# FFN blocks: TensorE transposes the gated rows at the head of a step

### Which function is being tuned?

```python
gu = jnp.einsum('th,efh->tef', x, gate_up_weights)        # per expert, F = 352
act = jax.nn.silu(gu[..., :F]) * gu[..., F:]
y = jnp.einsum('tef,te,ehf->th', act, combine, down_weights)
sgu = x @ shared_gate_up.T                                # shared, two halves of 352
sact = jax.nn.silu(sgu[:, :Fs]) * sgu[:, Fs:]
y = y + sact @ shared_down.T
```

### What does the change do?

TensorE transposes block n's gated rows at the head of step n, ahead of the first half of the gate-up product of block n + 1, and no longer behind it. In the expert stage ScalarE copies them ahead of the high parts 0 and 1, and runs SiLU ahead of the high parts 2 and 3. VectorE makes the low half of the transposed rows ahead of the gate-up low part 0, and the gating product ahead of low part 2. The work and the buffers are the same; the shared stages change on TensorE alone.

```diff
--- before.py
+++ after.py
@@ -1378,9 +1378,9 @@
 
             def step(n, u, i, left):
 
+                hidden_transposes(n, u)
                 if left >= 2:
                     gate_up(n + 1, 1 - u, range(KC // 2))
-                hidden_transposes(n, u)
                 if left >= 3:
                     transposes(n + 2, u, i + 1)
                 if left >= 2:
@@ -1445,19 +1445,19 @@
             def step(n, u, i, left):
                 if streamed:
 
+                    hidden_copy(n)
                     if left >= 2:
                         if left == 2:
                             act.wait_ge(next_loaded, 64)
                         e = expert(n + 2)
                         gu_high(n + 2, 0, e)
                         gu_high(n + 2, 1, e)
-                    hidden_copy(n)
                     if left >= 3:
                         rows_copy(n + 2, u)
                     if left >= 2:
+                        silu(n + 1, 1 - u)
                         gu_high(n + 2, 2, e)
                         gu_high(n + 2, 3, e)
-                        silu(n + 1, 1 - u)
                     d_high(n + 1, expert(n + 1))
                 else:
                     hidden_copy(n)
@@ -1535,17 +1535,17 @@
                     dve.tensor_tensor(y[:, u], res[:, u], y_ps[:, u], ALU.add).then_inc(s_y, 1)
 
             def step(n, u, i, left):
+                dve.wait_ge(s_hT, n + 2)
+                dve.tensor_tensor(hT_lo[:], ht_ps[:], hT[:].bitcast(F32), ALU.subtract).then_inc(s_hTl, 1)
                 if streamed and left >= 2:
                     e = expert(n + 2)
                     gu_low(n + 2, 0, e)
-                dve.wait_ge(s_hT, n + 2)
-                dve.tensor_tensor(hT_lo[:], ht_ps[:], hT[:].bitcast(F32), ALU.subtract).then_inc(s_hTl, 1)
                 if left >= 3:
                     rows_low(n + 2, u)
+                if left >= 2:
+                    product(n + 1, 1 - u)
                 if streamed and left >= 2:
                     gu_low(n + 2, 2, e)
-                if left >= 2:
-                    product(n + 1, 1 - u)
                 if streamed:
                     d_low(n + 1, expert(n + 1))
                 result(n, u, i)
```

### What does the profiler show before the change?

How to read it: one execution, slowest core, us unless ns; L and a number is a source line. 1 busy time by engine, 2 the same in 40 slices (tenths; PEclk the granted TensorE clock), 3 DMA queues, 4 the chain that set the end, 5 groups by cost and what they waited for, 6 DMA issues and landing times. The chain is left out here.

```text
span 2093.3 us, 32467 instructions
## 1 busy us (share of the span) xinstructions
PE 1836.7 (88%) x9426; PEld 1567.4 (75%) x9426; DVE 1294.0 (62%) x1896; ACT 848.8 (41%) x1304; POOL 730.3 (35%) x488
## 2 busy tenths in 40 slices
PE   7679999499799998895968999999959889999798
PEld 5457777388688887894646888888748788888798
DVE  2267676533699999453646554555343389999755
ACT  1133322122588887221224232323112178888521
POOL 0033332322355554220006353434242145555322
PEclk9989999699899999997999999999969999999999
DMA  8843451289322321467772313130049812232255
GB/s 287 261 154 144 175 182 64 87 296 321 130 71 70 132 70 65 144 198 277 209 226 81 111 36 111 36 114 25 21 160 315 316 54 70 89 119 74 71 178 174
DMA packets 175678, 299.22 MB, mean 143 GB/s; under 512 B 15234, under 2 KB 67074, under 8 KB 173314
## 3 DMA queue, kind: packets, MB, share of 16 engines
q1 hardware_dynamic: 131458, 248.13, 35.1%
q0 software_dynamic: 10368, 33.56, 5.0%
q10 hardware_dynamic: 33792, 16.78, 2.8%
HBM read 183.86 MB, written 114.56 MB: 143 GB/s over the span
## 5 line engine op out<-in xcount | busy, mean ns | idle before, releaser
L1601 POOL TENSOR_TENSOR m_gu_lo<-m0w_gu,m_gu_hi 128x704 fp32r<-128x704 f32 x80 | 155.1, 1939 | 156.0 <-ACT m_gu_hi L1430 155.9
L1601 POOL TENSOR_TENSOR m_gu_lo<-m1w_gu,m_gu_hi 128x704 fp32r<-128x704 f32 x80 | 154.0, 1925 | 157.5 <-ACT m_gu_hi L1430 157.5
L1430 ACT ACTIVATE m_gu_hi<-m1w_gu 128x704 fp32r (+1 forms) x160 | 126.3, 793 | 31.4 <-PE m1e_gu_ps L99 27.3
L1430 ACT ACTIVATE m_gu_hi<-m0w_gu 128x704 fp32r (+1 forms) x160 | 126.2, 793 | 30.6 <-PE m0e_gu_ps L99 26.1
L1583 POOL DMA_INDIRECT sorted_rows<-m_src,m_slot x64 | 61.9, 968 | 156.6 <-DMA m_src<-xn 133.3
L97 PE MATMUL t_s_ps<-t_a_hi,t_x_hi 128*128 128x512 f32 x256 | 107.5, 420 | 7.5 <-DVE t_z L846 5.4
L1503 DVE TENSOR_TENSOR m_gu_lo<-m0w_gu,m_gu_hi 128x704 fp32r<-128x704 f32 x80 | 106.8, 1335 | 6.9 <-ACT m_gu_hi L1430 6.8
L1503 DVE TENSOR_TENSOR m_gu_lo<-m1w_gu,m_gu_hi 128x704 fp32r<-128x704 f32 x80 | 106.0, 1326 | 7.9 <-ACT m_gu_hi L1430 7.9
L97 PE MATMUL t_q_ps<-t_wq_hi,t_x_hi 128*128 128x512 f32 x256 | 102.7, 401 | 5.8 <-ACT t_qsq L713 4.1
L97 PE MATMUL t_o_ps<-t_v_hi,t_p_hi 128*128 128x512 f32 x256 | 105.3, 411 | 2.3 <-DVE logits L877 1.9
L97 PE MATMUL m1e_gu_ps<-m_gu_hi,m1e_xT 128*128 128x352 f32 x312 | 105.1, 337 | 0.6 <-DVE m_gu_lo L1503 0.6
(11 more groups left out here) (350 smaller groups left out, 5325.0 us busy)
## 6 DMA issues: line engine op xcount, KB each, us to landing
expert_rows<-m_y SPq DMA_DIRECT2D x78, 256.0 KB, 2.0
v<-p_v_st SPq DMA_DIRECT2D x64, 256.0 KB, 4.1
a<-p_a_st ACTq DMA_DIRECT2D x64, 256.0 KB, 5.6
a_raw<-a SPq DMA_DIRECT2D x32, 512.0 KB, 6.4
v_raw<-v SPq DMA_DIRECT2D x32, 512.0 KB, 8.9
m_src<-xn SPq DMA_DIRECT2D x64, 256.0 KB, 4.6
m_res<-x SPq DMA_DIRECT2D x64, 256.0 KB, 6.2
m0w_gu<-in_gu SPq DMA_DIRECT2D x9, 1408.0 KB, 7.9
```

What stands on the lines that cost most here:

```text
L1430: act.activation(gu_hi[:, c], gu_raw(e, c), ACT.Copy).then_inc(s_guhi, 1)
L1601: pool.tensor_tensor(gu_lo[:, c], gu_raw(e, c), gu_hi[:, c].bitcast(F32), ALU.subtract).then_inc(s_gulo[1], 1)
```

### How long did it take before?

| Of the profile | value |
|---|---|
| span of the profiled execution | 2093.3 us |
| TensorE busy | 1836.7 us, 88% |
| VectorE, ScalarE, GpSimd busy | 1294.0, 848.8, 730.3 us |
| expert stage of layer 0, first to last transposition of gated rows | 553.0 to 832.9 us, 39 blocks |
| VectorE in one undisturbed expert step | gate-up low parts 0.87 each (2), hidden low 0.55, rows low 0.68, product 0.51, down low 1.88 (3 parts), result 0.68 us |
| ScalarE in one expert step | gate-up high parts 0.79 each (4), hidden copy 0.47, rows copy 0.59, SiLU 0.45, down high 1.67 us (3 parts) |
| first 128x352 matmul after transposes, and a usual one | 0.41 and 0.32 us |
| shared step of layer 0, second half: product, last down matmul, next gate-up matmul | 903.81 (0.52 long), 904.97, 905.20 us |

### What was expected?

The prediction took VectorE, slowed by GpSimd's splits, to bound the expert steps: 2093 us plus 8 us there and about 5 us for a second TensorE switch in the shared steps gave 2106 us, range 2072 to 2128.

### Faster or slower?

The kernel now needs 0.78% more time.

The changed kernel takes 2109.61 us (median of four runs, 2105.24 to 2114.45), the kernel before 2092.68 us beside it: a ratio of 1.0078, with an interval of 1.0055 to 1.0101, so it is 16.9 us slower. The profiled execution after has a span of 2103.6 us and is the fastest of its runs, the one before (2093.3 us) among the slower of its own; the pair of traces shows 10 us of the 17.

What follows compares the result with a forecast made beforehand.

Steps and rivals of the forecast that it cites:

- a symptom of a full VectorE: Expert steps: TensorE's 45.8 us of waits come from VectorE, busy 47.60 of 50 us, falling behind half a microsecond a step.
- 6.04 us of VectorE's own work: Expert step: VectorE's work when nothing disturbs it, of the table's rows; reordering removes none of it.
- 1.4 us of standing still: Expert step: estimated time the third low part, or the down splits, wait out of GpSimd's 1.72 us.
- low part 2 would wait out most of a GpSimd split: Expert step, new order: the third low part, or the down splits, wait out most of GpSimd's 1.72 us.
- +15 us at full size: Expert steps: 7.4 us a step against 7.24 before, taken as +0.2 us x 76.
- +8 with slack: Expert steps: half of the +15 us, since the early hidden rows give some slack.
- the shared steps would have no new wait: Shared steps: the product is ready 0.9 us before the down product ends, so TensorE has no new wait.
- a second switch from transposes to products: Shared steps: TensorE's extra switch costs 0.09 us (0.41 against 0.32), about +5 us over 60 steps.
- the added contention comes of SiLU and the product going first: Expert steps: with SiLU ahead, VectorE is at the product when GpSimd gets the fourth part; 1.4 us a step estimated.

### Why was the prediction right in its time, and which step of it was wrong?

The forecast was 2106 us, in a range of 2072 to 2128; 2109.6 us was measured. The main cause is that in the expert stage VectorE, not TensorE, sets the pace. So the waits that the change took from TensorE, 25 us, bought nothing: with GpSimd's weight splits (its subtractions for the low parts of the gate-up weights) cut from 704 to 64 columns, VectorE's own low parts took 0.89 us instead of 1.32, and the old order ran in 2044.5 us instead of 2092.7. The 17 us that the new order loses are two costs of like size:

1. VectorE stands still longer for GpSimd: its gate-up low parts went from 1.32 to 1.73 us on average. With GpSimd's splits cut to 64 columns the old and the new order take 2044.5 and 2052.4 us, a gap of 8 us instead of 17, so 9 us go with the splits.
2. TensorE waits in the first step of each of the six calls: with the first steps alone put back in the old order the kernel took 2101.95 us, 7.7 us less.

With both taken away the new order takes 2042.7 us, and nothing of the loss is left. How the 17 us divide is less certain than that. In the traces, one execution each, the two expert calls with their transitions (from the last SiLU of the shared call ahead of them to the first of the one behind) take together 8.7 us more than before the change. With the first steps put back they take 4.1 us more than before the change, and with the splits cut in both orders the new one takes 3.4 us more than the old; so the traces put 4 to 5 us there on the splits. About 3 us of these are TensorE's waits for input rows by DMA (14.1 us in both layers, against 10.9, and 11.8 against 11.4 with the splits cut).

- That TensorE's 45.8 us of waits for the hidden rows were a symptom of a full VectorE: right. They fell to 20.6 us, and the kernel got slower; TensorE's weight loads now stand idle ahead of the hidden transposes instead. For these two groups, in layer 0 from 545 to 840 us, the idle time before them was 32.3 us (down product) and 1.3 us (hidden transposes) before the change, and is now:

```profile
L97 PEld LDWEIGHTS m0e_y_ps<-m_d_hi,m0e_hT 128*128 128x128 f32 x117 | 22.0, 188 | 22.3 <-issue 13.0 <-DVE m0e_hT_lo L1539 5.5
...
L1363 PEld LDWEIGHTS m0e_ht_ps<-all_ident,m0e_hidden 128*128 128x128 f32 x117 | 12.4, 141 | 17.9 <-issue 9.5 <-DVE m0e_hidden L1498 7.9
```

- That the expert step would take 7.4 us, 6.04 us of VectorE's own work and 1.4 us of standing still, against 7.24 before: near in the sum, and in part by luck. That low part 2 would wait out most of a GpSimd split is right; it shares 1.34 us with one on average, and its own time went from 1.32 to 2.06 us. But the parts of the sum are off. With the splits cut VectorE is busy for 5.78 us a step, less than the 6.04 us of durations, as successive instructions overlap a little in the trace; after the change it is busy for 7.37 us, so it stands still for 1.6 us, and 1.1 us before (6.89 us busy). The two errors cancel.
- That this is 0.2 us a step over the old order, +15 us at full size and +8 with slack: too much a step, and near in the total by luck. The 7.24 us before was one of three intervals that repeat, 7.31 us on average, and the difference to 7.4, 0.16 us, stood in the sum as 0.2; 0.16 x 76 is 12 us and not 15. Measured were 0.05 us in the regular course (7.31 to 7.36 us), as VectorE paid the rest out of its idle time (from 5% to under 1%), and 0.14 us on average from 600 to 800 us, where one place counts too at which the loop over the blocks is split in two. The half that the forecast took for slack had no price behind it; against its +8 us stand 9 us from the kernels with cut splits, 10.7 us from the one with its first steps put back, and 4 to 5 us from the traces.
- What such a low part waits for: the one that began 0.13 us after a split of GpSimd took 2.33 us and ended 0.75 us after the split, while a subtraction with a PSUM source took 0.68 us beside a split as well as away from one. The Trainium skill (SBUF — State Buffer, section "SBUF: two separate sides") has it that VectorE and GpSimd share a pair of ports, and that of a VectorE instruction with two SBUF inputs and a GpSimd instruction that reads SBUF the one that starts first gets the pair for its whole instruction. The traces agree, with these 2.33 and 0.68 us and with the other order of starts: in the changed kernel with the splits cut, a split of GpSimd that began 0.04 us after a low part of VectorE took 1.03 us, while the low part took its usual 0.88 us; with VectorE idle (old order, splits cut) one took 0.32 us.
- That the shared steps would have no new wait: wrong for the first step of a call, right for the others; and the sum has no such wait for the expert steps either. Ahead of the first hidden transposes TensorE waits 1.3 us in each of four shared calls and about 2.1 us in each of two expert ones, 9.4 us in all. The sum put nothing in for this, and it cost the 7.7 us named above.
- That a second switch from transposes to products costs 0.09 us a step, +5 us in all: wrong. The interval of the shared steps of layer 0, second half, went from 6.71 to 6.68 us, so the switch costs nothing that shows there. A term that isn't there stood in the sum about where the first step's wait belonged, which was left out; that the total came out near is in part luck.
- That the added contention comes of SiLU and the product going first: not shown for that part by itself. The experiments first took these two for the sole cause. The kernel before with them alone moved ahead took 2154.9 us, but with gate-up low parts at 1.36 us, so mostly by another loss; the whole change without them took 2184.4 us, as TensorE then stops for the product at the head, 42.7 us a layer, and its low parts still took 1.51 us. The added contention is that of the whole order.

### What carries over to other kernels?

When one engine waits often for another that is over 90% busy, count the work of the busy one per step before moving the wait: a new order can only bring what that engine has in idle time. Its busy time can hold standing time, for VectorE here 1.6 us of 7.4. Where VectorE and GpSimd work side by side, what counts is which of VectorE's instructions lies beside GpSimd's: here one with a PSUM source cost nothing there, one with two SBUF sources lost up to 1.5 us. And an order that leans on the step before it has a first step without one: put the cost of that into the sum, once for each call.

### What did the runs show of the hardware?

The granted clock was lower in two kernels whose TensorE stopped again and again: in the expert stage of layer 0, from 600 to 800 us, it was 1.00 before and after the change, 0.97 in the kernel before with SiLU and the product alone moved ahead, and 0.91 in the changed kernel with these two alone put back. In that stretch TensorE waited for the low half of the hidden rows 9 times for 1.5 us before the change (13.3 us in all), 11 times for at most 0.4 us after it (3.9 us), 12 times for 1.8 us with the two moved ahead (21.2 us), and for the product 12 times for 2.1 us with the two put back (25.8 us). These fractions lie between the chip's two levels, 1.2 and 2.4 GHz, so the lower one held for part of the time. Like waits did not always go with the same clock: with the two moved ahead TensorE waited for those rows 38.3 us in layer 0 and 38.2 us in layer 1, and the clock was 0.97 here and 0.92 from 1730 to 1900 us, in the expert stage of layer 1. Over that kernel's runs the time goes with the clock: the run of 2126.4 us had a mean granted clock of 0.947, the three of 2152 to 2159 us had 0.933 to 0.937. How much of the loss of the two kernels is the clock and how much the waits themselves was not separated.
